# Graph attention layer on eight cores: the opening loads of x and the weights joined into fewer transfers

## The edit

Before, the first five transfers are x tile 0, K's first weights, Q's first weights, x tile 1 and x tile 2, each with a semaphore of its own. After it, the host lays x tile 0 and K's first weights side by side in one array (128 rows of 3584 bytes), Q's first weights and x tile 1 in a second, and x tile 2 stays alone. They land in a slot of the transposed-probabilities buffer that isn't used until later, and each joined pair has one semaphore. K's and Q's second weights, and their third, also come as one transfer each. The order of the bytes in the queue is x tile 0, K, Q, x tile 1, x tile 2, then K and Q second, the first tile of adj, V, the second tile of adj, the bias, K and Q third; before, the order was the same. The second batch's x goes where it went before, without its wait.

```diff
--- before.py
+++ after.py
@@ -77,6 +77,11 @@
             (O, slice(0, D))]
 W_BY_VECTOR = 4
 V_PIECE, O_PIECE = 4, 7
+
+
+W_TRANSFERS = [(0,), (1,), (2, 3), (4,), (5, 6), (7,)]
+FIRST_W = [N, N + G * P]
+FIRST_X = [0, N + 2 * G * P, 2 * N + 2 * G * P]
 
 
 
@@ -185,8 +190,8 @@
         engine.wait_ge(semaphore, count)
 
 
-def build(nc, x_t, x, adj, w0, w1, w2, w3, w4, w5, w6, w7, bv, bo, out):
-    weights = (w0, w1, w2, w3, w4, w5, w6, w7)
+def build(nc, x0_k0, q0_x1, x2, k1_q1, v, k2_q2, o, x_t, x, adj, bv, bo, out):
+    late_weights = (k1_q1, v, k2_q2, o)
     with ExitStack() as ctx:
         def sb(name, shape, dt=F32):
             return ctx.enter_context(nc.sbuf_tensor(name, shape, dt))
@@ -225,18 +230,43 @@
         neg_mean, rstd, minus_half = sb("neg_mean", [P, NT, 1]), sb("rstd", [P, NT, 1]), sb("minus_half", [P, 1])
 
 
+        w_first = pt[:, 2].rearrange("p a m n -> p (a m n)")
         w_early = pt[:, 1].rearrange("p a m n -> p (a m n)")
         w_late = resid[:, 0].rearrange("p t d -> p (t d)")
 
+        def width(i):
+
+            _, cols = W_PIECES[i]
+            return G * (cols.stop - cols.start)
+
+        def transfer_of(i):
+
+            return next(n for n, pieces in enumerate(W_TRANSFERS) if i in pieces)
+
+        def w_flat(pieces):
+
+            total = sum(width(i) for i in pieces)
+            if O_PIECE in pieces:
+                return w_late[:, 0:total]
+            if pieces[0] < len(FIRST_W):
+                first_col = FIRST_W[pieces[0]]
+                return w_first[:, first_col:first_col + total]
+            first_col = sum(width(i) for i in range(len(FIRST_W), pieces[0]))
+            return w_early[:, first_col:first_col + total]
+
         def w_raw(i):
 
-            width = [G * (cols.stop - cols.start) for _, cols in W_PIECES]
-            if W_PIECES[i][0] == O:
-                flat = w_late[:, 0:width[i]]
-            else:
-                first = sum(width[:i])
-                flat = w_early[:, first:first + width[i]]
-            return flat.rearrange("p (t o) -> p t o", t=G)
+            pieces = W_TRANSFERS[transfer_of(i)]
+            first_col = sum(width(k) for k in pieces if k < i)
+            return w_flat(pieces)[:, first_col:first_col + width(i)].rearrange("p (t o) -> p t o", t=G)
+
+        def x_first(t):
+
+            return w_first[:, FIRST_X[t]:FIRST_X[t] + N]
+
+        def x_first_loaded(t):
+
+            return (w_loaded[0], w_loaded[1], x2_loaded)[t]
 
         kt_hi, kt_lo, qt_hi, qt_lo = (kq_parts[:, :, part] for part in (K_HI, K_LO, Q_HI, Q_LO))
         k_stack, q_stack = kq_stack[:, :, :, 0], kq_stack[:, :, :, 1]
@@ -252,9 +282,9 @@
 
         last_bank = [chunk_bank[0]] + score_bank
 
-        w_loaded = [sem(f"w_loaded{i}") for i in range(len(W_PIECES))]
+        w_loaded = [sem(f"w_loaded{i}") for i in range(len(W_TRANSFERS))]
         bv_loaded, bo_loaded, resid_loaded = sem("bv_loaded"), sem("bo_loaded"), sem("resid_loaded")
-        x_loaded = [sem(f"x_loaded{t}") for t in range(G)]
+        x2_loaded, x_loaded = sem("x2_loaded"), [sem(f"x_loaded{t}") for t in range(G)]
         adj_loaded = [sem(f"adj_loaded{t}") for t in range(NT)]
         stack_loaded = [[sem(f"stack_loaded{g}_{a}") for a in range(A)] for g in range(G)]
         stored = sem("stored")
@@ -324,22 +354,18 @@
 
         @block.sync
         def _(sp):
-            def load_w(i):
-                src = weights[i]
-                sp.dma_start(w_raw(i), src).then_inc(w_loaded[i], 16)
-
-            def load_x(b, t):
-                if b:
-
-                    sp.wait_ge(x_lo_by_vector, t + 1)
-                sp.dma_start(x_cols[:, t, :], x_t[b, t * P:(t + 1) * P, :]).then_inc(x_loaded[t], 16)
+            def load_w(n):
+                sp.dma_start(w_flat(W_TRANSFERS[n]), late_weights[n - len(FIRST_W)]).then_inc(w_loaded[n], 16)
+
+            def load_x(t):
+                sp.dma_start(x_cols[:, t, :], x_t[t * P:(t + 1) * P, :]).then_inc(x_loaded[t], 16)
 
             def load_adj(b, t):
                 sp.dma_start(adj_rows[:, t, :], adj[b, t * P:(t + 1) * P, :]).then_inc(adj_loaded[t], 16)
 
             def load_adj_half(b, half):
 
-                sp.wait_ge(max_done, UNITS * b - UNITS_H * (HALVES - 1 - half))
+                wait(sp, max_done, UNITS * b - UNITS_H * (HALVES - 1 - half) if b else 0)
                 for n2 in range(PER_HALF):
                     load_adj(b, half * PER_HALF + n2)
 
@@ -370,31 +396,21 @@
                 sp.wait_ge(y_ready, NT * b + t + 1)
                 sp.dma_start(out[b, t * P:(t + 1) * P, :], resid[:, b, t, :]).then_inc(stored, 16)
 
-            load_x(0, 0)
-            load_w(0)
-            load_w(1)
-            load_x(0, 1)
-            load_x(0, 2)
+            sp.dma_start(w_first[:, FIRST_X[0]:FIRST_W[1]], x0_k0).then_inc(w_loaded[0], 16)
+            sp.dma_start(w_first[:, FIRST_W[1]:FIRST_X[2]], q0_x1).then_inc(w_loaded[1], 16)
+            sp.dma_start(x_first(2), x2).then_inc(x2_loaded, 16)
             load_w(2)
+            load_adj(0, 0)
             load_w(3)
-            load_adj(0, 0)
-            load_w(4)
             load_adj(0, 1)
             load_bias(bv_rows, bv, bv_loaded)
+            load_w(4)
+            stack(0, 0, lambda: load_adj_half(0, 1))
             load_w(5)
-            load_w(6)
-
-            def load_other_half():
-
-                for t in range(PER_HALF, NT):
-                    load_adj(0, t)
-
-            stack(0, 0, load_other_half)
-            load_w(7)
             load_bias(bo_rows, bo, bo_loaded)
             stack(0, 1)
             for t in range(G):
-                load_x(1, t)
+                load_x(t)
             load_resid(0)
             stack(0, 2)
             stack(1, 0, lambda: load_adj_half(1, 0))
@@ -432,7 +448,7 @@
 
             def x_parts(t):
 
-                pool.wait_ge(x_loaded[t], 16 * B)
+                pool.wait_ge(x_loaded[t], 16)
 
                 pool.wait_ge(kq_done, 2 * G)
                 pool.wait_ge(v_done, NT)
@@ -777,12 +793,12 @@
         def _(act):
             def w_high_part(i):
                 w, cols = W_PIECES[i]
-                act.wait_ge(w_loaded[i], 16)
+                act.wait_ge(w_loaded[transfer_of(i)], 16)
                 nc.scalar.activation(w_hi[:, w, :, cols], w_raw(i), ACT.Copy).then_inc(w_hi_ready, 1)
 
             def x_high_part(t):
-                act.wait_ge(x_loaded[t], 16)
-                nc.scalar.activation(xt_hi[:, t, 0:HN], x_cols[:, t, 0:HN], ACT.Copy).then_inc(x_hi_ready, 1)
+                act.wait_ge(x_first_loaded(t), 16)
+                nc.scalar.activation(xt_hi[:, t, 0:HN], x_first(t)[:, 0:HN], ACT.Copy).then_inc(x_hi_ready, 1)
 
             def exponential(u):
                 act.wait_ge(max_done, u + 1)
@@ -888,13 +904,13 @@
                                         ALU.subtract).then_inc(w_lo_by_vector, 1)
 
             def x_other_half(t):
-                dve.wait_ge(x_loaded[t], 16)
-                nc.vector.tensor_copy(xt_hi[:, t, HN:N], x_cols[:, t, HN:N]).then_inc(x_hi_by_vector, 1)
+                dve.wait_ge(x_first_loaded(t), 16)
+                nc.vector.tensor_copy(xt_hi[:, t, HN:N], x_first(t)[:, HN:N]).then_inc(x_hi_by_vector, 1)
 
             def x_low_part(t):
                 dve.wait_ge(x_hi_ready, t + 1)
                 dve.wait_ge(x_hi_by_vector, t + 1)
-                nc.vector.tensor_tensor(xt_lo[:, t, :], x_cols[:, t, :], xt_hi[:, t, :].bitcast(F32), ALU.subtract).then_inc(x_lo_by_vector, 1)
+                nc.vector.tensor_tensor(xt_lo[:, t, :], x_first(t), xt_hi[:, t, :].bitcast(F32), ALU.subtract).then_inc(x_lo_by_vector, 1)
 
             def chunk(kind, index, b, bank):
                 if kind == "k":
@@ -1102,11 +1118,18 @@
         return np.asarray(w).T[:, cols].reshape(G, P, -1).transpose(1, 0, 2)
 
     matrices = (L0_gnn_Wk, L0_gnn_Wq, L0_gnn_Wv, L0_gnn_Wo)
-    shared = {f"w{i}": rows(matrices[w], cols) for i, (w, cols) in enumerate(W_PIECES)}
-    shared |= {"bv": L0_gnn_bv, "bo": L0_gnn_bo}
-    split = {"x_t": x.transpose(0, 2, 1), "x": x, "adj": adj}
+    flat = [rows(matrices[w], cols).reshape(P, -1) for w, cols in W_PIECES]
+    k0, q0, k1_q1, v, k2_q2, o = (np.concatenate([flat[i] for i in pieces], axis=1) for pieces in W_TRANSFERS)
+    shared = {"k1_q1": k1_q1, "v": v, "k2_q2": k2_q2, "o": o, "bv": L0_gnn_bv, "bo": L0_gnn_bo}
     shared = {name: np.ascontiguousarray(a) for name, a in shared.items()}
-    own = [shared | {name: np.ascontiguousarray(a[c * B:(c + 1) * B]) for name, a in split.items()} for c in range(CORES)]
+    x_cols = x.transpose(0, 2, 1)
+    own = []
+    for c in range(CORES):
+        mine = slice(c * B, (c + 1) * B)
+        x_0, x_1, x_2 = x_cols[c * B].reshape(G, P, N)
+        split = {"x0_k0": np.concatenate([x_0, k0], axis=1), "q0_x1": np.concatenate([q0, x_1], axis=1), "x2": x_2,
+                 "x_t": x_cols[c * B + 1], "x": x[mine], "adj": adj[mine]}
```

(1 more changed line is left out.)

## The computation

```python
def ref(x, encoding_bias, Wq, Wk, Wv, bv, Wo, bo):
    q = (x @ Wq.T).reshape(B, N, NUM_HEADS, HEAD)
    k = (x @ Wk.T).reshape(B, N, NUM_HEADS, HEAD)
    v = (x @ Wv.T + bv).reshape(B, N, NUM_HEADS, HEAD)
    a = jnp.einsum('bnhd,bmhd->bhnm', q, k) * SCALE + encoding_bias[:, None, :, :]
    pad_mask = jnp.all(a == 0, axis=-1)
    a = jnp.where(pad_mask[..., None], -jnp.inf, a)
    a = jnp.nan_to_num(jax.nn.softmax(a, axis=-1))
    o = jnp.einsum('bhnm,bmhd->bnhd', a, v).reshape(B, N, HIDDEN)
    return o @ Wo.T + bo

out = layernorm(x + ref(x, adj, Wq, Wk, Wv, bv, Wo, bo))
```

## Baseline

| | |
|---|---|
| time, median of 3 runs | 163.16 us (162.41 to 164.10) |
| time of the profiled execution | 161.65 us |
| its span, slowest core | 159.8 us (all cores 159.1 to 159.8) |
| TensorE matmul busy | 151.8 us, 95% |
| VectorE busy | 128.4 us, 80% |
| ScalarE busy | 121.0 us, 76% |
| GpSimd busy | 51.6 us, 32% |
| bytes moved by the queue | 19.01 MB in 10656 packets |

### Profiler output for the unedited kernel

The page is one execution under the profiler, slowest core; times in us unless marked ns, Lnnn a source line. Parts: engine busy times, 40 slices in busy tenths (PEclk is TensorE's granted clock), DMA queues, the critical chain, the costliest instruction groups (busy, mean ns, idle before and its releaser), DMA issues.

```text
span 159.8 us, 3480 instructions; the slowest of 8 cores (159.1 to 159.8 us)
## 1 busy us (share of the span) xinstructions
PE 151.8 (95%) x1031; PEld 113.3 (71%) x1031; DVE 128.4 (80%) x332; ACT 121.0 (76%) x293; POOL 51.6 (32%) x92
## 2 busy tenths in 40 slices
PE   7699999999999999999999999999999999999960
PEld 2287879888558888548885869966598846868750
DVE  0466969988989997558798749998799996998793
ACT  3348679898678999949989968986969967896200
POOL 2002405008895682000412004750004880372212
PEclk9999999999999999999999999999999999999997
DMA  4996999995699008296247900007810111001022
GB/s 140 196 296 211 183 252 260 250 206 152 189 201 201 4 0 184 49 242 166 92 139 180 202 10 0 4 2 164 197 32 4 51 49 53 0 2 49 4 98 98
DMA packets 10674, 19.23 MB, mean 120 GB/s; under 512 B 1696, under 2 KB 4768, under 8 KB 10656
## 3 DMA queue, kind: packets, MB, share of 16 engines
q1 hardware_dynamic: 10656, 19.01, 46.8%
HBM read 8.00 MB, written 1.57 MB: 60 GB/s over the span
## 4 chain that ended last, share of the span: by engine, by line
PE 90%; DMA 3%; ACT 2%; DVE 1%; issue 1%; SPq 1%; POOLq 0%; POOL 0%; ACTq 0%
PE turn_bank L668 29%; PE chunk_bank L537 24%; PE o_bank L688 14%; PE score_bank L657 13%; DMA pt<-w 3%; PE score_bank L537 3%; PE chunk_bank L630 2%; PE turn_bank L569 1%; PE score_bank L637 1%; PE chunk_bank L592 1%; PE chunk_bank L569 1%; PE chunk_bank L602 1%; ACT w_hi L781 1%; POOLq L190 0%; DVE kq_parts L908 0%
## 5 line engine op out<-in xcount | busy, mean ns | idle before, releaser
L789 ACT ACTIVATE p_rows<-p_rows,neg_max 128x512 f32<-128x512 f32 x96 | 68.7, 717 | 8.4 <-DVE neg_max L881 8.0
L881 DVE CUSTOM_DVE_ANT_0 p_rows<-score_bank,adj_rows 128x512 f32<-128x512 f32 x94 | 62.6, 682 | 3.1 <-PE score_bank L657 1.8
L668 PEld LDWEIGHTS turn_bank<-ident,p_rows 128*128 128x128 f32 x384 | 45.4, 141 | 20.0 <-ACT p_rows L789 10.2
L668 PE MATMUL turn_bank<-ident,p_rows 128*128 128x128 f32 x384 | 58.8, 276 | 0.0
L837 ACT ACTIVATE pt<-turn_bank 128x512 f32<-128x512 f32 x52 | 30.7, 591 | 10.4 <-PE turn_bank L668 9.4
L657 PE MATMUL score_bank<-kq_stack 96*128 96x512 f32 x88 | 38.3, 435 | 0.0
L1025 DVE COPY pt<-turn_bank 128x512 f32<-128x512 f32 x44 | 30.2, 686 | 6.9 <-PE turn_bank L668 6.5
L688 PE MATMUL o_bank<-pt,v_rows 128*32 128x512 f32 (+1 forms) x224 | 23.5, 537 | 0.0
L789 ACT ACTIVATION_READ_ACCUMULATOR p_rows<-p_rows,neg_max 128x1 f32 x96 | 18.2, 190 | 0.0
L657 PEld LDWEIGHTS score_bank<-kq_stack 96*128 96x128 f32 x88 | 16.6, 189 | 0.9
L480 POOL TENSOR_TENSOR ot_lo<-o_cols,ot_hi 128x512 fp32r<-128x512 f32 x3 | 3.9, 1295 | 31.6 <-ACT ot_hi L828 31.6
(11 more groups left out here) (113 smaller groups left out, 211.6 us busy)
## 6 DMA issues: line engine op xcount, KB each, us to landing
kq_stack<-kq_parts SPq DMA_DIRECT2D x72, 128.0 KB, 2.5
adj_rows<-adj SPq DMA_DIRECT2D x8, 256.0 KB, 4.7
x_cols<-x_t SPq DMA_DIRECT2D x6, 256.0 KB, 4.4
resid<-x SPq DMA_DIRECT2D x2, 768.0 KB, 5.8
out<-resid SPq DMA_DIRECT2D x8, 192.0 KB, 1.9
pt<-w SPq DMA_DIRECT2D x6, 192.0 KB, 6.9
pt<-w SPq DMA_DIRECT2D x1, 576.0 KB, 9.1
resid<-w SPq DMA_DIRECT2D x1, 576.0 KB, 5.6
```

The lines of the kernel that those rows point to most:

```text
L668: last = pe.transpose(turn_bank[u % TURN_BANKS][:, m * P:(m + 1) * P], p_rows[:, u % SLOTS, m * P:(m + 1) * P], ident[:, :])
L789: nc.scalar.activation(p_rows[:, u % SLOTS, :], p_rows[:, u % SLOTS, :], ACT.Exp, bias=neg_max[:, column(u):column(u) + 1], scale=-1.0, ac ...
L881: nc.vector.tensor_tensor_reduce(p_rows[:, u % SLOTS, :], bank_of(u)[:, :], adj_rows[:, t, :], -1.0, BIG, ALU.add, ALU.min, neg_max[:, col ...
```

## Expected

It took the opening transfers to bound the first 15 us: 163.16 - 0.9 (Q's products start earlier) + 0.2 (lost again at V's weights) = 162.46, say 162.4 us, range 161.5 to 163.3.

## Measured

The edit hardly moved the run time (+0.39%).

| | before | changed |
|---|---|---|
| time, median of 20 runs each | 162.26 us | 163.05 us |
| ratio | 1 | 1.0039, 95% interval 1.0021 to 1.0057 |
| time of the profiled execution | 161.65 us | 162.45 us |
| its span, slowest core | 159.8 us | 160.6 us |
| its spans, all cores | 159.1 to 159.8 us | 159.0 to 160.6 us |

In some executions the cores of one half of the chip show a lower granted clock and the kernel takes longer, up to 183.65 us; the medians include these, while the counts of cores and the ratios (which are not quotients of the medians) leave them out. The last two lines count the cores of many executions (of the kernel before, those that ran beside the first four experiments). The change made the kernel slower by 0.39%, about 0.6 us. The middle core lost 0.2 us; what grew was the share of late cores, and the metric is the slowest of eight.

A forecast was written before the change was run, and what follows sets the result against it.

The forecast's parts named there:

- TensorE's wait ahead of Q's products bounds the opening, and what is saved there is kept to the end: First 15 us: TensorE idles 1.25 us until Q's first weights arrive; behind that it is 95% busy, so savings stay.
- K's products start 0.3 us later: Opening: x tile 0 lands with K's weights, both by 4.27 against 3.89 us, so K's products start about 0.3 us later.
- The dip of the queue's rate follows the second transfer, so Q's weights and x tile 1 land near 5.5 us: Queue at 4.5 to 5.0 us: the second transfer precedes the dip; Q's products start near 6.9 instead of 7.82, saving 0.9 us.
- V's weights would take 0.2 us of the gain back: ScalarE's wait at 13.63 us for V's weights stays; with 0.4 us slack before the first transposes, roughly 0.2 us is lost.
- The way to the other side: Opening: dip stays in bytes, x tile 1 gates Q's weights, K and Q pair lands later; TensorE's waits give about 164.4 us.

The follow-up runs named there:

- the first four experiments: Against the kernel before: opening alone joined, 1.0048; later pairs alone joined, 1.0010; changed kernel with O's weights early, 1.0073; kernel before with O's weights early, 1.0031.

## Afterwards

### Why the prediction was wrong

It forecast 162.4 us from 163.16, half a per cent faster; the kernel became 0.39% slower (163.05 against 162.26 us in the medians of 20 runs, interval of the ratio 1.0021 to 1.0057). That 163.05 still lies within its range of 161.5 to 163.3 is luck: it started from the median of three runs, 163.16, and twenty runs of the same kernel gave 0.9 us less.

**The main cause of the loss** is an idle gap of TensorE that the first joined transfer opens. x tile 0 and K's first weights now land together and late, so K's first product starts at 5.62 us in the median core instead of 4.90, while the nine filler matmuls ahead of it end by 5.2 us at the latest. In some of the cores in which TensorE has not yet come to its faster level when the gap starts, it goes on at 1.2 GHz through K's products, two fillers and Q's first products (0.63 us for a product instead of 0.39 to 0.47), and the first scores start about 1 us late: at 15.18 and 15.35 us in two such cores, where the median cores of their executions had 14.27 and 14.04. The share of late cores grew with the joined opening: with it alone 16 of 80 core spans were over 160.3 us, with the whole change 34 of 136, before 9 of 248 (and 8 of 96 with the later pairs alone joined). The time is that of the slowest of eight cores, so a quarter of late cores can move it by 0.6 us, though the median core moves by 0.2. The cause is shown from both sides. With two more fillers, which bridge the gap and leave the landing late (K's first product at 5.49 us in the median), the changed kernel took 0.9995 of the time of the kernel before (0.9970 to 1.0021), with 8 late cores of 96. With two fewer in the kernel before, whose transfers were not touched, it took 1.0077 (1.0043 to 1.0110), with 33 of 96.

The level is read from the durations: the same 512 columns take twice as long in one stretch as in the other. The granted clock of the profile stands at 1.00 from the start through these stretches, so it doesn't show a slow level that lasts from the first filler. It does show a later fall: in the slowest core with seven fillers TensorE had come to the faster level, stood idle for 1.21 us ahead of Q's products, and then had a granted clock of 0.50 from about 7.5 to 11 us, with products 0.43 us apart. A fall of that size shows in the mean granted clock of a core's span (0.981 or less, against 0.987 or more): 8 of 96 spans had it with seven fillers, 7 of 280 with the opening joined and nine fillers, none of 96 with eleven, and 2 of 592 with nine fillers and the opening not joined. The Trainium skill, "TensorE: Matmul & The Clock Gate", Part 1 (The HAM clock gate), states that the array has two levels, 1.2 GHz when it has been idle and 2.4 GHz after sustained work. The traces here agree: 0.43 us from one product to the next at the start, 0.23 us later.

**Step by step.**

- *TensorE's wait ahead of Q's products bounds the opening, and what is saved there is kept to the end.* Right for the slowest core of the kernel before, and the second half held in nearly all cores. But in the changed kernel's core with the latest first transfer TensorE stood idle for 1.38 us ahead of K's products and had no wait ahead of Q's, so there the first transfer set the pace. From the first scores to the end of the span every core of the profiled executions of both kernels needs 145.6 to 145.8 us, but for two that waited for a copy of K and Q parts and need 146.3.
- *K's products start 0.3 us later.* Too small: 0.7 us in the median (4.90 to 5.62). The later of the two separate landings was taken as the price. But the joined transfer landed later than either: ScalarE began with x at 4.65, when before it already began with K's weights at 4.23. Nothing of the joined transfer could be used until all of it was in, and in the slowest core 720 KB had been moved when the 448 KB of the first one were complete. The Trainium skill, "DMA: Bandwidth & Descriptors", in the section "Why a DMA increments its semaphore by 16 and not by 1", gives a mechanism that fits: several DMA engines share a transfer, finish independently, and only the full count says that all has landed. No run here shows the single engines.
- *The dip of the queue's rate follows the second transfer, so Q's weights and x tile 1 land near 5.5 us.* This step failed, and with it the whole gain of 0.9 us. Q's weights were ready at 6.97 in the median, 0.4 us later than before (6.57), and Q's products start at 7.75 in the median (7.85 in the slowest core) instead of the forecast 6.9. The dip did become milder (from 4.5 to 5.0 us 175 to 332 GB/s in the eight cores, against 0 to 126 before), and by 5.5 us the queue had moved about 870 to 980 thousand bytes, close to the 918 thousand (896 KB) that end with the second transfer. Yet its weights were rounded only from 6.32 to 7.49 us, when 1180 to 1390 thousand had been moved. So what the step had wrong is that a transfer lands when the queue has moved its bytes: bytes of later transfers go by first. How much of the delay comes from that, and how much from the 256 KB of x tile 1 that share the semaphore of Q's weights, wasn't tried apart.
- *V's weights would take 0.2 us of the gain back.* Not put to the test, as there was no gain to take from. ScalarE waited for them in three cores before and in none after. The step named a slack of 0.4 us, which alone would take back 0.5 of 0.9; how it came to 0.2 isn't in its lines.
- *The way to the other side: 0.3 us at the start, 0.4 at Q, 0.5 at the second K, 164.4 us.* The direction was right, and Q's weights did land 0.4 us later. The waits were added up, though, where one hides the other: Q's first product moved by 0.5 us in all, the first scores by 0.3, and the second K's weights held nothing up. The rest is TensorE's slower level behind the gap, and no step of the prediction looked at when the fillers end.

The later pairs of K and Q weights have no measurable part in it: joined alone, with the first five transfers apart but in their new place, they gave 1.0010 (0.9985 to 1.0034).

**What stays open.** How the late cores divide among the causes isn't known. In the profiled execution of the changed kernel itself no core went through Q's products at the slower level; its slowest core (160.6 us) had instead waited 0.6 us for a late copy of K and Q parts at about 35 us. With the opening alone joined, one late core (160.8 us) had kept 1.2 GHz behind the gap; the other (160.5 us) had no gap and waited for Q's weights. With O's weights issued early as well, the one late core (160.9 us) had kept 1.2 GHz.

Nor is it known what decides in which core the slower level goes on. In these three executions seven cores had fillers at the slower level to 5.20 us and then a gap of 0.4 us or more. Two kept that level beyond Q's first product, one through K's products, and four had the faster level by K's second product.

Waits for a late copy of K and Q parts were in 2 of 8 cores of the changed kernel and in 4 of 8 with eleven fillers. There were none in the kernel before (with nine or seven fillers), with the opening alone or the pairs alone joined, or with O's weights issued early. With one execution of each to look at, it isn't settled whether the change makes them more frequent. They don't carry the mean loss: with O's weights early and no such wait the ratio was 1.0073, and with eleven fillers and four of them 0.9995. Why the queue's rate dips near 5 us was not tried, nor were the two opening joins apart.

### What to carry to other kernels

Filler matmuls that bridge a load are sized for that load: when a change moves the first landing, compare the end of the fillers with the start of the first product in every core before counting anything else. Here joining made every part wait for the whole (K's first weights, with x tile 0, went from 4.23 to 4.97 us), so join what is needed together, not what is needed first with what is needed next. And bytes moved are not yet bytes landed: compare the landing with the count of what the queue has moved. Where the metric is the slowest of eight cores, look at the spread of the spans, since a median core that moves by 0.2 us can hide a change of 0.6.

### What the runs showed that was not expected

- A gap of 0.7 to 1.1 us behind some 3 to 4 us of fillers at 1.2 GHz can leave TensorE at that level for another 3 to 4 us of work (with the opening alone joined: fillers to 5.20, products at half pace up to 9.67), and can also do nothing: of the eight cores with seven fillers three went through it, a fourth lost the faster level again in the wait for Q's weights, and four did not.
- The profile's granted clock showed 1.00 in a stretch where matmuls took twice their usual time, when the slower level had lasted from the first filler; where the level fell later it showed 0.50 (8 to 10 us of the slowest core with seven fillers). For the opening, durations of like matmuls are the better witness. The window 6 to 7 us of core 0 with seven fillers, whose products take 0.63 us (the third value from the end is the granted clock):

```profile
6.00:7.00 1.00, 1.00 (x4) 0.45 (x3) 0.62 (x2) 0.07 (x1) 0.00 (x0) 1.00 0.89 244
```

- O's 576 KB of weights with their bias, moved ahead of the first stack copies, cost the kernel before 0.31% (1.0005 to 1.0058). The reason wasn't looked for.
